# Sparse experts on one core: GpSimd's indirect writes of results without their two waits on TensorE

## The chip, the cores and the metric

The kernel runs on one core of one Trainium2 chip. The metric is the device time of one execution in microseconds (us). A core has five engines with one instruction stream each: TensorE (PE in the profile: matmuls and transposes), VectorE (DVE), ScalarE (ACT), GpSimd (POOL) and SyncE (SP, which here only starts transfers). They synchronize with counting semaphores: an instruction adds to a counter when it is done, and another engine waits for a value of it.

## The reference, cut to what matters

Eight residual blocks follow each other, an attention and a feed-forward block in each of four layers, on a tensor of 4 x 256 tokens of 256 features. The change touches the last block alone, a mixture of 64 experts of which each token takes 8:

```python
router_logits = x @ gate_w
routing_weights, selected = jax.lax.top_k(router_logits, K)        # K = 8 of E = 64
routing_weights = jax.nn.softmax(routing_weights, axis=-1)
...
gate = jax.lax.ragged_dot(hidden_sorted, gate_proj_w, group_sizes)  # H = 256 -> I = 96
up = jax.lax.ragged_dot(hidden_sorted, up_proj_w, group_sizes)
down = jax.lax.ragged_dot(jax.nn.silu(gate) * up, down_proj_w, group_sizes)
unsort = jnp.argsort(order)
out = down[unsort].reshape(-1, K, h)
out = jnp.sum(out * routing_weights[..., None], axis=1)
```

## The kernel before, in words

Ahead of this block the kernel computes the other seven, and then `head()` the routing, in which GpSimd scatters each token's row (features, choices, weights) into the slots of its eight experts in HBM, `slots_in`, with 64 indirect writes at L3327. The sparse experts run in `few()` (from L3584). They are `ns` = 58 experts, numbers 4 to 61, each with `CAP` = 192 slots. Experts are taken in pairs `j`: a pair has 384 slots, loaded by one transfer `xe<-slots_in` as three rows for each of 128 partitions. All arithmetic is fp32 split into two parts, so each product is three matmuls (`mm3`, L351 to L353).

TensorE runs one loop of steps, one expert in each: in step k come the 12 matmuls of expert k-7 for gate and up (`tensor_up`), the 6 of expert k-11 for down (`tensor_down`) and 3 transposes that turn half of a pair's rows (`tensor_turn`, L3667). Each of the three ends with an addition to a semaphore, called TensorE's report in what follows: `up`, `down` and `xt` (the trace's `normed_T`). The other engines run the same loop behind it, each instruction with a wait:

- ScalarE: the gate's Silu `sg` (L3742, waits `up`), the cast `x7h` of the turned rows (L3747, waits `xt`), the result copies `ye` out of PSUM with the routing weight as scale (L3757, waits `down`), the cast `h7h` (L3762) and the cast `w7h` of weights (L3145).
- VectorE: the low parts `x7l` (L3785), `h7l` (L3791) and `w7l` (L3150, two SBUF inputs), gate times up `h` (L3824), and every two pairs five small operations (`row_meta`) that make the target rows `di` and scales `wd`.
- GpSimd: the indirect writes, below.

A pair yields three chunks q = 3j, 3j+1, 3j+2 of 128 result rows of 256 values (one copy in the first expert's step, two in the second's), 87 chunks in all. `ye` has `NY` = 8 buffers used in turn; ScalarE copies into one only after its last write has landed. For each chunk GpSimd issues one indirect DMA (L3885) that writes the 128 rows to their places in `rows_out`. GpSimd makes the transfer's descriptors itself, which is the busy time of these rows; the data move later. Before each write it waits for the copy (`ye.at(q + 1)`), every sixth time for `row_meta`, and for one of TensorE's reports: the middle chunk of a pair for `up` of step 2j+7, the first and third for `xt` of step 2j+10 and 2j+11, all capped at 58.

After the last writes SyncE loads the eight result rows of each token in four parts (`rw<-rows_out`, 2 MB each), as the writes that they need land. Meanwhile TensorE computes experts 62 and 63 densely; TensorE, GpSimd and VectorE add up the eight copies, and the output is stored.

Of the kernel before, what the change touches and what calls it, by code (L numbers as in the profile page):

```python
# [3583 lines left out]
def few(nc, io, m, sig):  # L3584
# [5 lines left out]
    T, V, A, G, S, B = nc.tensor, nc.vector, nc.scalar, nc.gpsimd, nc.sync, m.B  # L3590
    w7, prev, last = m.weights, m.x, m.xlast
    ns, nl = LAST - FIRST, 2 * (E7 - LAST)
# [3 lines left out]
    up, gate, hid, hidh, hidl, down = dense.up, dense.gate, dense.hid, dense.hidh, dense.hidl, dense.down  # L3596
    xld = [sig(f"load{8 + s}" if s < 4 else f"ld_rows{s}", 16 * -(-ns // (2 * NX))) for s in range(NX)]
    xt, xh, xl, ye = [sig(n, c) for n, c in (
        ("normed_T", ns), ("normed_T_hi", ns), ("normed_T_lo", ns), ("rows_out_sbuf", chunks))]
# [8 lines left out]
    def dense_done(t):  # L3608
        return x.at(4 * (nl - 2 + t // 4) + t % 4 + 1)
# [260 lines left out]
    def gpsimd():  # L3870
        G.wait_ge(*prev.at(8 * FIRST))
        for n in range(3):
            for to in (m.h7h[n], m.h7l[n]):
                G.memset(to[:, CAP:512 - CAP].bitcast(F32), 0.0).then_inc(gap.sem, 1)
        G.wait_ge(*m.cleared.at(16 * 8))
        for q in range(chunks):
            if q % 6 == 0:
                G.wait_ge(*meta.at(5 * (q // 6) + 5))
            G.wait_ge(*ye.at(q + 1))
            j, i = divmod(q, 3)  # L3880
            if i == 1:
                G.wait_ge(*up.at(min(ns, 2 * j + 7)))
            else:
                G.wait_ge(*xt.at(min(ns, 2 * j + (10 if i == 0 else 11))))
            G.indirect_dma_start(  # L3885
                out=m.buf_out, out_offset=bass.IndirectOffsetOnAxis(ap=m.di7[:, q:q + 1], axis=0),
                in_=m.ye7[q % NY][:], in_offset=None, bounds_check=NONE - 1,
                oob_is_err=False).then_inc(ysc[q % NY].sem, 16)

        for n in (3, 2, 1):  # L3890
            gpsimd_sum(n)
        G.wait_ge(*redg.at(5))
        G.wait_ge(*dense_done(3))
        G.tensor_tensor(m.X[:, by_gpsimd, :], m.X[:, by_gpsimd, :], m.rw7[3][:, by_gpsimd, 0, :],
                        ALU.add).then_inc(xg.sem, 1)
        gpsimd_sum(0)
        G.wait_ge(*redg.at(6))
        G.wait_ge(*xg.at(1))
        G.tensor_tensor(m.X[:, by_gpsimd, :], m.X[:, by_gpsimd, :], m.rw7[0][:, by_gpsimd, 0, :],
                        ALU.add).then_inc(xg.sem, 1)  # L3900

    def gpsimd_sum(n):
        r, had = m.rw7[n], m.rw7[3]
        G.wait_ge(*rld[n].at(16))
        G.tensor_tensor(r[:, by_gpsimd, 0, :], r[:, by_gpsimd, 0, :], r[:, by_gpsimd, 1, :],
                        ALU.add).then_inc(redg.sem, 1)
        if n in (1, 2):
            G.wait_ge(*redg.at(6 - 2 * n))
            G.tensor_tensor(had[:, by_gpsimd, 0, :], had[:, by_gpsimd, 0, :], r[:, by_gpsimd, 0, :],
                            ALU.add).then_inc(redg.sem, 1)  # L3910

    return {"tensor": tensor, "scalar": scalar, "vector": vector, "gpsimd": gpsimd, "sync": sync}


# [206 lines left out]
```

## Time and profile before

| what | value |
|---|---|
| times of 3 runs | 687.09, 688.85, 689.16 us, median 688.85 us |
| profiled execution, own time | 688.87 us |
| its span in the trace | 687.1 us |
| busy: PE, DVE, ACT, POOL | 90%, 74%, 62%, 55% of the span |
| sparse experts' writes, first to last start | 517.4 to 655.5 us |
| 87 indirect writes (L3885), busy | 93.0 us |

The profiled execution's time is 1.8 us above its span, and 0.02 us from the median. The page lists groups of instructions as "line engine operation out<-in"; "[idle <-X]" behind a row of a timeline is the time that the engine stood idle just before, and what the profile takes to have ended that. Ends of TensorE's rows are modelled. "issue" means that nothing the profile sees was waited for, "remote" that the releaser's record is not in it.

### The profile page before, as it was taken

The numbers are of one execution on the slowest core, as the hardware profiler recorded it, in microseconds if no ns is written. First come the engines' busy times: TensorE is split into PE (matmuls) and PEld (weight loads), VectorE is DVE, ScalarE is ACT, GpSimd is POOL, SyncE is SP. The second block draws the span as 40 slices with busy tenths as digits, with TensorE's granted clock in tenths as the row PEclk, the third lists the DMA queues.
The fourth block names the chain that finished last, engine by engine and source line by source line (L and its number), as shares of the span: only waits on it lengthen the run. The fifth ranks groups of instructions, "written<-read, shape, count | busy, mean of one in ns | idle before, by whom it ended". The sixth has DMA issues, their size and how long they took to land.

```text
span 687.1 us, 14178 instructions
## 1 busy us (share of the span) xinstructions
PE 617.3 (90%) x4950; PEld 511.4 (74%) x4950; DVE 509.3 (74%) x1498; ACT 426.8 (62%) x1149; POOL 377.4 (55%) x531
## 2 busy tenths in 40 slices
PE   4998989898899889989999999898899999989793
PEld 3977868775589845677888778666699989979662
DVE  6494589989856778685558788738788888878367
ACT  3635578849644478777766656452358978888420
POOL 6615848964600226334543878665506666766654
PEclk9999999999999999999999999998999999999898
DMA  8998113100110050049100212533458878885493
GB/s 312 328 284 275 73 57 124 64 1 1 21 31 1 1 229 1 1 146 367 60 1 10 77 56 80 184 133 109 144 181 280 283 259 298 301 268 175 142 369 124
DMA packets 47682, 100.49 MB, mean 146 GB/s; under 512 B 7381, under 2 KB 27942, under 8 KB 46228
## 3 DMA queue, kind: packets, MB, share of 16 engines
q1 hardware_dynamic: 40356, 82.33, 35.7%
q0 software_dynamic: 7248, 17.18, 6.8%
q8 instruction: 42, 0.69, 0.4%
q14 instruction: 36, 0.29, 0.1%
HBM read 60.04 MB, written 43.12 MB: 150 GB/s over the span
## 4 chain that ended last, share of the span: by engine, by line
PE 48%; DVE 24%; ACT 11%; POOL 8%; issue 6%; another core or an unknown queue 2%; DMA 0%; DVEq 0%; POOLq 0%; ACTq 0%
PE bank L351 10%; PE bank L353 9%; PE bank L352 9%; PE bank L2670 3%; PE bank L2642 3%; PE bank L3667 3%; DVE st L384 2%; PE bank L2660 2%; POOL hl L1240 2%; ACT p6n L2706 2%; DVE HN L404 2%; DVE sc6n L2751 1%; ACT ye L3757 1%; DVE X L3464 1%
## 5 line engine op out<-in xcount | busy, mean ns | idle before, releaser
L3885 POOL DMA_INDIRECT rows_out<-ye,di x87 | 93.0, 1069 | 58.0 <-issue 21.1
L3327 POOL DMA_INDIRECT slots_in<-row,si x64 | 65.4, 1022 | 28.1 <-issue 16.1
L2706 ACT ACTIVATE p6n<-sc6n,mn6n 128x128 f32<-128x128 f32 x128 | 50.3, 395 | 38.2 <-DVE mn6n L2751 35.8
L2809 POOL TENSOR_SCALAR p6n<-p6n,ri6n 128x128 f32<-128x128 f32 x120 | 44.1, 385 | 47.4 <-DVE ri6n L2765 47.1
L351 PE MATMUL bank<-x7h,w7h 128*96 128x192 f32 x232 | 62.2, 268 | 6.6 <-DVE h L3824 3.9
L353 PE MATMUL bank<-x7h,w7l 128*96 128x192 f32 x232 | 58.6, 252 | 0.1
L352 PE MATMUL bank<-x7l,w7h 128*96 128x192 f32 x232 | 58.6, 253 | 0.0
L351 PE MATMUL bank<-w7h,h7h 96*128 96x256 f32 x164 | 49.8, 304 | 9.2 <-ACT ye L3757 5.1
L398 POOL TENSOR_TENSOR rs<-ve,neghalf 128x2 f32<-128x2 f32 x32 | 23.3, 729 | 60.3 <-DVE ve L392 60.0
L3150 DVE TENSOR_TENSOR w7l<-w7f,w7h 128x640 fp32r<-128x640 f32 x60 | 49.4, 823 | 3.8 <-issue 1.5
L353 PE MATMUL bank<-w7h,h7l 96*128 96x256 f32 x164 | 47.5, 290 | 0.4 <-issue 0.4
L3145 ACT CAST w7h<-w7f 128x640 fp32r<-128x640 f32 x64 | 47.6, 746 | 0.0
L352 PE MATMUL bank<-w7l,h7h 96*128 96x256 f32 x164 | 47.3, 288 | 0.2 <-issue 0.2
L351 PEld LDWEIGHTS bank<-x7h,w7h 128*96 128x96 f32 x232 | 37.5, 162 | 11.0 <-issue 6.6
L3757 ACT ACTIVATE ye<-bank,wd 128x256 f32<-128x256 f32 x87 | 39.0, 489 | 4.1 <-PE bank L353 2.9
L351 PEld LDWEIGHTS bank<-w7h,h7h 96*128 96x128 f32 x164 | 32.0, 195 | 12.8 <-issue 8.2
L2751 DVE CUSTOM_DVE_ANT_0 sc6n<-bank,nm 128x128 f32<-128x128 f32 x128 | 29.2, 284 | 13.8 <-PE bank L2642 13.7
L352 PEld LDWEIGHTS bank<-x7l,w7h 128*96 128x96 f32 x232 | 37.7, 162 | 0.3 <-issue 0.3
L353 PEld LDWEIGHTS bank<-x7h,w7l 128*96 128x96 f32 x232 | 37.5, 162 | 0.3 <-issue 0.3
L3747 ACT CAST x7h<-bank 128x384 fp32r<-128x384 f32 x58 | 27.9, 484 | 15.0 <-PE bank L3667 11.9
L2670 PE MATMUL bank<-Bw,op 128*128 128x256 f32 x128 | 36.9, 413 | 0.0
L3785 DVE TENSOR_TENSOR x7l<-bank,x7h 128x384 fp32r<-128x384 f32 x58 | 31.6, 547 | 6.7 <-ACT x7h L3747 5.1
(475 smaller groups left out, 2213.3 us busy)
## 6 DMA issues: line engine op xcount, KB each, us to landing
w7f<-in_w SPq DMA_DIRECT2D x64, 320.0 KB
xe<-slots_in SPq DMA_DIRECT2D x29, 432.0 KB
slots_in<-zt SPq DMA_DIRECT2D x7, 1728.0 KB, 19.4
rows_out<-zt SPq DMA_DIRECT2D x8, 1024.0 KB, 10.8
rw<-rows_out SPq DMA_DIRECT2D x4, 2048.0 KB
w0raw<-in_w SPq DMA_DIRECT2D x3, 768.0 KB
wo<-in_w_o SPq DMA_DIRECT2D x1, 2048.0 KB
raw<-in_w SPq DMA_DIRECT2D x2, 704.0 KB
```

Source lines behind the costliest of these rows:

```text
L351: T.matmul(out, lh, rh, start=first, stop=False, **kw)
L352: T.matmul(out, lh, rl, start=False, stop=False, **kw)
L353: return T.matmul(out, ll, rh, start=False, stop=last, **kw)
L2670: i = T.matmul(B[7][:, h * 256:h * 256 + 256], m.op6[k % 2][:, h * 128:h * 128 + 128], m.Bw[:, p, :], start=(p == 0 and h == 0), stop=(p = ...
L2706: a = A.activation(m.p6n[q % 5][:, i, :], m.sc6n[q % 3][:, i, :], ACT.Exp, bias=m.mn6n[q % 5][:, i:i + 1], scale=-1.0, accum_out=m.su6n[q ...
L2751: v = V.tensor_tensor_reduce(out=m.sc6n[q % 3][:, 2 * s + h, :], in0=B[2 + s][:, h * 128:h * 128 + 128], in1=m.nm6[:, 2 * (q // 8) + h, 0: ...
L2809: a = G.tensor_scalar(p, p, m.ri6n[q % 5][:, i:i + 1], 1.0, ALU.mult, ALU.mult)
L3145: A.copy(self.high(e)[:], self.whole(e)).then_inc(self.hi.sem, 1)
L3150: V.tensor_tensor(self.low(e)[:], self.whole(e), self.high(e)[:].bitcast(F32), ALU.subtract).then_inc(self.lo_v.sem, 1)
L3327: G.indirect_dma_start(out=m.buf_in, out_offset=bass.IndirectOffsetOnAxis(ap=m.si7[:, t, j:j + 1], axis=0), in_=m.row7[:, t, :], in_offset ...
L3757: A.activation(m.ye7[q % NY][:], out_bank(q), ACT.Copy, scale=m.wd7[:, 0, q:q + 1]).then_inc(ye.sem, 1)
L3885: G.indirect_dma_start(out=m.buf_out, out_offset=bass.IndirectOffsetOnAxis(ap=m.di7[:, q:q + 1], axis=0), in_=m.ye7[q % NY][:], in_offset= ...
```

## The change

GpSimd's two alternative waits on TensorE's reports are removed. What stays ahead of a write is the wait for its own copy and, every sixth time, for `row_meta`.

```diff
             G.wait_ge(*ye.at(q + 1))
-            j, i = divmod(q, 3)
-            if i == 1:
-                G.wait_ge(*up.at(min(ns, 2 * j + 7)))
-            else:
-                G.wait_ge(*xt.at(min(ns, 2 * j + (10 if i == 0 else 11))))
             G.indirect_dma_start(
                 out=m.buf_out, out_offset=bass.IndirectOffsetOnAxis(ap=m.di7[:, q:q + 1], axis=0),
```

No instruction of TensorE, ScalarE, VectorE or SyncE moves; lines behind it are five lower. On GpSimd, in the middle of the stage (chunks 38 to 43), the rows before are these; `rows_out_sbuf` is the semaphore of the copies `ye`, `normed_T` that of the turns `xt`:

```order
L3885 DMA rows_out<-ye_458,di_465 8192x256 [waits normed_T,rows_out_sbuf]
L3885 DMA rows_out<-ye_459,di_465 8192x256 [waits normed_T,rows_out_sbuf]
L3885 DMA rows_out<-ye_452,di_465 8192x256 [waits up,rows_out_sbuf]
L3885 DMA rows_out<-ye_453,di_465 8192x256 [waits normed_T,rows_out_sbuf]
L3885 DMA rows_out<-ye_454,di_465 8192x256 [waits normed_T,rows_out_sbuf,row_meta]
L3885 DMA rows_out<-ye_455,di_465 8192x256 [waits up,rows_out_sbuf]
```

And with the change:

```order
L3880 DMA rows_out<-ye_458,di_465 8192x256 [waits rows_out_sbuf]
L3880 DMA rows_out<-ye_459,di_465 8192x256 [waits rows_out_sbuf]
L3880 DMA rows_out<-ye_452,di_465 8192x256 [waits rows_out_sbuf]
L3880 DMA rows_out<-ye_453,di_465 8192x256 [waits rows_out_sbuf]
L3880 DMA rows_out<-ye_454,di_465 8192x256 [waits rows_out_sbuf,row_meta]
L3880 DMA rows_out<-ye_455,di_465 8192x256 [waits rows_out_sbuf]
```

The writes keep their order and number; each loses its wait on TensorE and keeps the one on ScalarE's copy.

## Rows read from the trace of the kernel before

**Rows 1.** The page's chain that ended last, by engine, share of the span.
```profile
PE 48%; DVE 24%; ACT 11%; POOL 8%; issue 6%; another core or an unknown queue 2%; DMA 0%; DVEq 0%; POOLq 0%; ACTq 0%
```
**Rows 2.** Windows: us; PE, PEld, DVE, ACT, POOL busy; PE clock; DMA share; GB/s.
```profile
517.00:632.00 115.00, 107.83 (x1000) 102.59 (x999) 95.76 (x250) 97.73 (x261) 75.00 (x71) 1.00 0.82 272
...
645.00:655.00 10.00, 9.26 (x39) 7.66 (x40) 1.47 (x4) 4.76 (x12) 6.80 (x7) 0.70 0.72 254
```
**Rows 3.** Waits in 520 to 632: engine, line, releaser; total us, times, longest.
```profile
POOL rows_out L3885 <- PE bank L3667: 13.5, 11, 1.7
POOL rows_out L3885 <- PE bank L353: 8.3, 6, 1.7
ACT x7h L3747 <- PE bank L3667: 7.8, 10, 1.9
...
ACT sg L3742 <- PE bank L353: 4.5, 5, 1.5
```
**Rows 4.** The page's group of the indirect writes: busy, mean ns, idle before.
```profile
L3885 POOL DMA_INDIRECT rows_out<-ye,di x87 | 93.0, 1069 | 58.0 <-issue 21.1
```
**Rows 5.** Timeline of 578 to 593, GpSimd: start, us, row, [idle before <- releaser].
```profile
580.21 0.98 POOL L3885 DMA_INDIRECT rows_out<-ye,di  x1 [0.30 <-issue]
582.93 0.98 POOL L3885 DMA_INDIRECT rows_out<-ye,di  x1 [1.75 <-PE bank L3667]
584.22 1.56 POOL L3885 DMA_INDIRECT rows_out<-ye,di  x1 [0.30 <-DVE wd L3815]
...
590.25 0.98 POOL L3885 DMA_INDIRECT rows_out<-ye,di  x1 [0.30 <-issue]
592.61 0.98 POOL L3885 DMA_INDIRECT rows_out<-ye,di  x1 [1.38 <-PE bank L3667]
```
**Rows 6.** Timeline of 578.5 to 593, ScalarE.
```profile
579.58 0.84 ACT L3757 ACTIVATE ye<-bank,wd 128x256 f32<-128x256 f32 x2
...
582.13 0.33 ACT L3742 ACTIVATE sg<-bank 96x192 f32<-96x192 f32 x1 [0.85 <-PE bank L353]
582.72 0.48 ACT L3757 ACTIVATE ye<-bank,wd 128x256 f32<-128x256 f32 x1
...
591.81 0.33 ACT L3742 ACTIVATE sg<-bank 96x192 f32<-96x192 f32 x1 [1.51 <-PE bank L353]
592.39 0.48 ACT L3757 ACTIVATE ye<-bank,wd 128x256 f32<-128x256 f32 x1
```
**Rows 7.** Timeline of 588.4 to 589, TensorE: the last matmul of a `tensor_up`.
```profile
588.57 0.25 PE L353 MATMUL bank<-x7h,w7l 128*96 128x192 f32 x1
```
**Rows 8.** Timeline of 508.7 to 509.3, ahead of the first write: TensorE and ScalarE.
```profile
508.86 0.26 PE L353 MATMUL bank<-x7h,w7l 128*96 128x192 f32 x1
...
509.15 0.33 ACT L3742 ACTIVATE sg<-bank 96x192 f32<-96x192 f32 x1 [0.60 <-PE bank L353]
```
**Rows 9.** Timeline of GpSimd: the first write, and the stage's last part.
```profile
517.43 1.00 POOL L3885 DMA_INDIRECT rows_out<-ye,di  x1 [11.53 <-ACT ye L3757]
...
631.87 0.98 POOL L3885 DMA_INDIRECT rows_out<-ye,di  x1 [1.27 <-PE bank L353]
...
635.02 0.98 POOL L3885 DMA_INDIRECT rows_out<-ye,di  x1 [0.30 <-issue]
...
646.37 1.07 POOL L3885 DMA_INDIRECT rows_out<-ye,di  x1 [2.32 <-ACT ye L3757]
```
**Rows 10.** Timeline around 645, ScalarE and TensorE; and 516.96, ScalarE.
```profile
516.96 0.84 ACT L3757 ACTIVATE ye<-bank,wd 128x256 f32<-128x256 f32 x2
...
645.12 0.84 ACT L3757 ACTIVATE ye<-bank,wd 128x256 f32<-128x256 f32 x2 [1.15 <-remote]
...
645.74 0.55 PE L351 MATMUL bank<-w7h,h7h 96*128 96x256 f32 x1 [3.42 <-ACT ye L3757]
```
**Rows 11.** Timeline of GpSimd in the scatter ahead of the stage.
```profile
484.71 0.96 POOL L3327 DMA_INDIRECT slots_in<-row,si  x1 [0.30 <-issue]
```
**Rows 12.** Timeline of VectorE around 584.2.
```profile
584.10 0.83 DVE L3150 TENSOR_TENSOR w7l<-w7f,w7h 128x640 fp32r<-128x640 f32 x1
```

## The prediction

> **What bounds the kernel now.** I read the page first. The chain that ended last is TensorE for 48% of the span and GpSimd for 8% [rows 1], an average over eight blocks, so the change is priced in its own stage. There, from 517 to 632 us, TensorE's rows fill 107.83 of 115.00 us at the full granted clock, ScalarE's 97.73, VectorE's 95.76, GpSimd's 75.00 [rows 2]. So TensorE is nearest to the bound, and at most 115.00 - 107.83 = 7.17 us can be had from its gaps. One step of TensorE serves one expert and 1.5 chunks: from the first write to the 73rd 517.43 to 635.02, 117.59 us, pass [rows 9], which is 117.59/72 = 1.633 us per write or 2.45 us per step.
>
> Next I read who waits. The waits view gives GpSimd 17 waits on TensorE, 13.5 + 8.3 = 21.8 us, and ScalarE waits on TensorE as well, 7.8 us in the casts and 4.5 us in the gates [rows 3]. I followed one report of those. The last matmul of a gate-and-up group ends at 588.57 + 0.25 = 588.82 [rows 7]; the gate of ScalarE that waits for it starts at 591.81, after an idle 1.51 us [rows 6]: 2.99 us late. Ahead of the first indirect write the same pair is 508.86 + 0.26 = 509.12 and 509.15 [rows 8]: 0.03 us. What differs in between is GpSimd. Its writes follow each other at 0.30 us; at 581.19 (580.21 + 0.98) and 591.23 (590.25 + 0.98) it stops to wait [rows 5], and ScalarE, idle until then, goes on at 582.13 and 591.81 [rows 6], 0.94 and 0.58 us after these ends. I read this so: while GpSimd makes descriptors without a break, TensorE's reports reach the others late, and they get through when GpSimd stands still. This is read from coincidence; no row shows the path of a report. It comes in a cycle: 582.93 to 592.61, 9.68 us for six writes, 1.613 each [rows 5].
>
> **What the change removes.** Two thirds of the writes lose a wait for `xt` and one third one for `up`. The instructions themselves cost nothing that shows: gaps between writes with both waits already met are 0.30 us (the write at 635.02 [rows 9]), and in the scatter ahead of the stage, where every second row has no wait listed, the gaps from 480.60 to 487.24 are 0.30 too [rows 11], which shows one of the six. So 0 us, and no gain there. No transfer moves in the order of its queue, and no instruction of another engine. The writes may go out earlier: 1.75 - 0.30 = 1.45 us at 582.93. Nobody is waiting for that: the waits view of the stage has no row in which ScalarE waits for a transfer, so the eight `ye` buffers come free in time already. The loads of the sums wait for the last writes, and the dense experts, sums and stores behind the stage shift with its end, one to one.
>
> **What goes with it: the pauses.** At 581.19 GpSimd has two copies in hand (579.58 + 0.84 = 580.42 [rows 6]) and stands for 1.75 us [rows 5]. In the changed kernel it starts on them at 581.49 and is through at 581.49 + 2 x 1.37 - 0.30 = 583.93, with 1.069 us for a mean write [rows 4] and the 0.30 gap, 1.37. By my reading the reports which woke ScalarE at 582.13 then come 0.58 to 0.94 us after 583.93, at 584.5 to 584.9: 2.4 to 2.7 us later. Then GpSimd pauses only where it has no copy left. Such a pause is the sum of three pieces. From the end of the last write to ScalarE's first instruction it is 0.58 to 0.94 us; from there to its next copy 591.81 to 592.39, 0.58, or 582.13 to 582.72, 0.59 [rows 6]; from a copy's start to the write of it 517.43 - 516.96 = 0.47 at the least and 646.37 - 645.12 = 1.25 at the most [rows 9, 10]. That is 1.63 to 2.78 us. The one pause for a copy inside the stage was 2.32 us, at 646.37 [rows 9]; I take it.
>
> How many writes fit between two pauses? The paced cycle has six [rows 5]. The stage's last part shows the unpaced kind: from chunk 72 on, the write at 635.02, the waits for turns stand at their cap of 58 and no row up to 643.07 has a pause, so from 631.87 to 646.37 nine writes run in 14.50 us, 1.611 each, and the pause for a copy ends it [rows 9]. But that run began with a paced stretch behind it, with copies in hand, and a run after a dry pause won't. I take seven, nearer to six than to nine. The period per write is then 1.37 + 2.32/7 = 1.70 us against 1.633 now, and for the 72 writes that were paced (1.701 - 1.633) x 72 = +4.9 us. The sum: 688.87 (the profiled execution, 687.1 of span and 1.8 around it; the median is 688.85, so no correction) + 4.9 = 693.8, **694 us**.
>
> The ends: nine writes and the shortest pause give 1.37 + 1.63/9 = 1.551, -5.9 us, 683.0; six and the longest give 1.37 + 2.78/6 = 1.833, +14.4 us, 703.3.
>
> **Two smaller terms.** A write that begins while VectorE makes `w7l` is longer: `w7l` runs from 584.10 for 0.83 us [rows 12], and the write at 584.22 takes 1.56 us in place of 0.98 [rows 5]. All excess over 0.98 is 93.0 - 87 x 0.98 = 7.7 us [rows 4], 0.09 us per write. Writes that start by no step of TensorE will hit `w7l` more or less often; from none to twice as often is -6.4 to +6.4 us for 72 writes if all of it were on the path. I take no change, since the number of `w7l` stays. The Trainium skill has a rule for this ("SBUF — State Buffer", Who interferes with whom): a VectorE instruction with two SBUF inputs contends with a GpSimd instruction that reads SBUF, and whichever issues first keeps the shared ports to its end. The trace agrees, with 584.22's 1.56 us; by this rule the change is a risk, with the 6.4 us as its worst.
>
> The other is the clock. In 645 to 655 the granted clock is 0.70 [rows 2], so it is at 1.2 GHz in place of 2.4 for about 0.6 of these 10 us, after TensorE had stood for 3.42 us [rows 10]. In the stage it is 1.00. Were a pause to grow to such a stand, it costs at most half of 6, 3 us, each time; one or two fit into the range.
>
> **Rivals.**
> *No change, 688.5 us.* The pause changes its cause but not the cycle: with the stage's last part as the pattern, nine writes and 2.32 us, the period is 1.37 + 2.32/9 = 1.628, -0.4 us. For it: 1.611 and 1.613 us per write are the same in the unpaced and the paced part [rows 5, 9]. Against it: those nine writes used up a stock of copies. It also holds if the reports are not late at all and TensorE's modelled ends are too early by 3 us; then GpSimd's starts matter to nobody, and 688.9 stays. Against that: 0.03 us in [rows 8] with the same model. The Trainium skill would side with this second way ("SBUF — State Buffer", Who interferes with whom): at the ports of SBUF, TensorE and ScalarE never wait on anyone. The 2.99 us of [rows 6, 7] do not fit it unless reports are another matter than ports; by that rule the time is 688.9.
>
> *Faster, 681.7 us.* Without a place in the step GpSimd stays close behind ScalarE, and its natural breaks let the reports through before they pile up. TensorE's work is 107.83/115.00 x 2.45 = 2.30 us a step [rows 2], GpSimd's 1.5 x 1.37 = 2.06, so GpSimd would have a break of 2 x 0.24 = 0.48 us in each two steps, with three writes between. If breaks of that length are enough, TensorE's gaps close: -7.17 us. The point from which it decides is the break that releases a report: 0.58 to 0.94 us in [rows 5, 6], above 0.48. That is against it; for it is that the 17 pauses cost GpSimd 21.8 us in which copies lie ready [rows 3, 6].
>
> *The change does nothing because its waits don't bind:* excluded by the 17 pauses.
>
> **How the numbers follow.** Slower by my cycle 0.58, no change 0.25, faster 0.17. The likeliest is 694 us. A measurement of this kernel tells about 0.3%, 2.1 us, from no change; the borders are 686.8 and 690.9. A cycle of eight writes (1.37 + 2.32/8 = 1.660, +1.9 us) counts as no change and is in the 0.25. The range goes from 685 to 704: it holds all of no change, nearly all of slower (the upper end 703.3, the two smaller terms, or two half-clock spells), and a weak form of faster; outside are some 0.13 of faster and 0.05 of a clock that falls again and again. The likeliest case's own range is 690.9 to 704.
>
> **What would show it.** Right: GpSimd's waits on TensorE are gone and those on `ye` take their place, at 1.6 to 2.8 us each, with runs of six to nine writes at 0.30 us gaps; the gates and casts of ScalarE idle longer than now, in fewer and longer waits (4.5 and 7.8 us), each ending within 1 us of the end of GpSimd's last write; TensorE's busy share between the first and the 73rd write falls below 94%; the first-to-73rd time is near 122.5 us. Seven writes is the weakest step: eight gives no change. The prediction is wrong if ScalarE's waits shrink while GpSimd's breaks are under 0.5 us, as then breaks of that length suffice, or if reports are as late as now with GpSimd idle.

## The result and the profile after

The changed kernel takes 693.1 us, median of 16 runs (688.12 to 700.95), the kernel before 687.59 us in 16 runs on the same chips (685.98 to 691.32). The ratio is 1.0071 with a 95% interval of 1.0047 to 1.0094: slower by 0.71%, 4.9 us of 687.59 (3.2 to 6.5). The ratio leaves out the two slowest runs of the changed kernel, 698.50 and 700.95 us, which were in the slow state; with them the medians lie 5.5 us apart. The profiled execution took 692.33 us with a span of 690.5, 3.4 us over the span before.

The page's group of the writes and the window that answers to the first of [rows 2]:

```profile
L3880 POOL DMA_INDIRECT rows_out<-ye,di x87 | 91.6, 1053 | 61.9 <-ACT ye L3757 31.7
```

```profile
517.00:637.00 120.00, 109.16 (x1012) 103.84 (x1011) 95.98 (x250) 97.68 (x262) 75.54 (x72) 1.00 0.79 262
```

The engines' busy times in the stage are nearly those of before, in 5 us more: TensorE's share falls from 107.83/115.00 = 94% to 109.16/120.00 = 91%. The first write starts at 516.31 and the 73rd at 637.79, 121.48 us or 1.687 per write, against 117.59 and 1.633 [rows 9]. The span's 3.4 us are these 3.9, less 1.1 by which the first write is earlier, and 0.6 more behind the 73rd.

In these two executions the loss is not spread evenly. The first 36 writes take 59.82 us against 58.92 before, 0.90 more; the second 36 take 2.99 more. Their windows, before and after, with the same 504 matmuls:

```profile
576.35:635.02 58.67, 54.23 (x504) 51.53 (x503) 48.45 (x127) 49.53 (x133) 38.55 (x36) 1.00 0.77 255
```

```profile
576.13:637.79 61.66, 54.26 (x504) 51.58 (x503) 48.56 (x126) 49.28 (x134) 38.30 (x36) 1.00 0.75 248
```

The waits in 520 to 637 (engine, line, releaser; total us, times, longest), answering to [rows 3]:

```profile
POOL rows_out L3880 <- ACT ye L3757: 18.7, 18, 2.7
...
ACT x7h L3747 <- PE bank L3667: 13.3, 14, 1.8
POOL rows_out L3880 <- DVE wd L3815: 9.8, 7, 1.6
PEld bank L351 <- DVE w7l L3150: 9.3, 11, 1.0
...
ACT x7h L3747 <- remote: 6.4, 6, 1.4
...
PE bank L351 <- DVE w7l L3150: 4.4, 7, 0.7
...
ACT sg L3742 <- remote: 2.6, 1, 2.6
```

GpSimd's 21.8 us of waits on TensorE are gone, and 18.7 + 9.8 = 28.5 us of waits for copies stand in their place. The profile puts the 9.8 down to VectorE's `wd`, because that ended last before the write, but it is the `wd` of the next six chunks. For the write at 556.14 below, `row_meta` was complete with the `di` that ended at 548.20, and its copy ended at 554.83 + 0.48 = 555.31:

```profile
548.04 0.16 DVE L3818 TENSOR_TENSOR di<-wd,xe 128x6 uint32<-128x6 f32 x1
```

```profile
554.83 0.48 ACT L3757 ACTIVATE ye<-bank,wd 128x256 f32<-128x256 f32 x1
```

ScalarE waits longer for turns (13.3 us where it was 7.8). Up to about 581 us the stage runs in one cycle, here its GpSimd rows:

```profile
556.14 0.98 POOL L3880 DMA_INDIRECT rows_out<-ye,di  x1 [1.36 <-DVE wd L3815]
557.91 1.07 POOL L3880 DMA_INDIRECT rows_out<-ye,di  x1 [0.79 <-ACT ye L3757]
559.28 0.98 POOL L3880 DMA_INDIRECT rows_out<-ye,di  x1 [0.30 <-issue]
560.57 0.98 POOL L3880 DMA_INDIRECT rows_out<-ye,di  x1 [0.30 <-issue]
562.34 1.17 POOL L3880 DMA_INDIRECT rows_out<-ye,di  x1 [0.79 <-ACT ye L3757]
563.82 0.98 POOL L3880 DMA_INDIRECT rows_out<-ye,di  x1 [0.31 <-issue]
566.14 0.98 POOL L3880 DMA_INDIRECT rows_out<-ye,di  x1 [1.34 <-DVE wd L3815]
```

Six writes take 566.14 - 556.14 = 10.00 us, where they took 9.68 [rows 5]. GpSimd stops three times, for 1.36, 0.79 and 0.79 us, where it stopped once for 1.38. The 0.79 is the price of waiting for a copy: it is ScalarE's end of the copy to the write's start, and a copy that is ready costs a gap of 0.30. The write behind the 1.36 starts 0.83 us after its copy's end, so all three are waits for a copy. From 581 us on, where most of the loss is, the cycle breaks up. There are runs of up to six writes, and the stop behind the longest is

```profile
610.15 1.07 POOL L3880 DMA_INDIRECT rows_out<-ye,di  x1 [2.73 <-ACT ye L3757]
```

The reports are late here as well. One turn of TensorE, and the cast that waits for it:

```profile
561.50 0.49 PE L3667 MATMUL bank<-ident,xe 128*128 128x128 f32 x3
```

```profile
564.45 0.48 ACT L3747 CAST x7h<-bank 128x384 fp32r<-128x384 f32 x1 [1.43 <-PE bank L3667]
```

The turn's rows end at 561.99, and the cast starts at 564.45, 2.46 us later, though ScalarE stood idle for the last 1.43 of them. At 564.45 GpSimd is in the middle of a write, 563.82 to 564.80, so this report did not come in a stop. Of the 20 casts for which ScalarE stood idle in 520 to 637 (the 14 and 6 above), 19 start while a write runs. From the late cast the delay goes on to VectorE and TensorE:

```profile
564.96 0.56 DVE L3785 TENSOR_TENSOR x7l<-bank,x7h 128x384 fp32r<-128x384 f32 x1 [1.05 <-issue]
...
566.94 0.35 DVE L3824 TENSOR_TENSOR h<-bank,sg 96x192 f32<-96x192 f32 x1
```

```profile
567.43 0.30 PE L351 MATMUL bank<-x7h,w7h 128*96 128x192 f32 x1 [0.71 <-DVE w7l L3150]
```

`x7l` needs the cast, `h` stands behind it in VectorE's order and ends at 567.29, and TensorE's next gate-and-up group, which waits for that `h`, starts 0.14 us later. The profile names `w7l`, but by the kernel's code the `w7l` of this group's expert is made two steps earlier, while every gate-and-up group before which TensorE stood idle for over 0.1 us starts some 0.15 us behind an `h`. So the lateness comes round to TensorE.

### The profile page after: what moved, and what is told of

Same layout as the page of the kernel before. It is cut to its first block, busy times and chain, and to the rows that moved or that the text cites. A ratio compares the mean times of both kernels' runs of the same rounds, so it can differ in the third digit from the quotient of the medians.

```text
span 690.5 us, 14105 instructions
## 1 busy us (share of the span) xinstructions
PE 618.0 (89%) x4950; PEld 512.0 (74%) x4950; DVE 508.5 (74%) x1498; ACT 426.3 (62%) x1149; POOL 373.3 (54%) x531
## 4 chain that ended last, share of the span: by engine, by line
PE 48%; DVE 23%; ACT 11%; POOL 8%; issue 7%; another core or an unknown queue 3%; DMA 0%; DVEq 0%; POOLq 0%; ACTq 0%
PE bank L351 10%; PE bank L353 9%; PE bank L352 8%; PE bank L2670 4%; PE bank L2642 3%; PE bank L3667 2%; PE bank L2660 2%; DVE st L384 2%; POOL hl L1240 2%; ACT p6n L2706 2%; ACT w7h L3145 2%; DVE HN L404 2%; ACT ye L3757 1%; PE bank L2650 1%
## 5 line engine op out<-in xcount | busy, mean ns | idle before, releaser
L3880 POOL DMA_INDIRECT rows_out<-ye,di x87 | 91.6, 1053 | 61.9 <-ACT ye L3757 31.7
```

Source lines behind the costliest of these rows:

```text
L3880: G.indirect_dma_start(out=m.buf_out, out_offset=bass.IndirectOffsetOnAxis(ap=m.di7[:, q:q + 1], axis=0), in_=m.ye7[q % NY][:], in_offset= ...
```

## The experiments

Two questions are asked: is it GpSimd's descriptor-making that makes the reports late, and if so, what did the removed waits do about it?

### Taking the writes away from GpSimd

```diff
 (SyncE's loop, step k, p = k - 12; GpSimd's loop over the chunks is taken out)
+            S.wait_ge(*ye.at(q + 1))
+            S.dma_start(m.buf_out[(86 - q) * 94:(86 - q) * 94 + 94, :], m.ye7[q % NY][0:94]).then_inc(
+                ysc[q % NY].sem, 16)
```

> The 87 indirect writes of GpSimd are taken out; SyncE writes 94 rows of each copy with a direct transfer to fixed places of rows_out instead, so the sum of each token's eight rows is not the reference's. Bytes moved and all waits of the other engines stay; GpSimd has no work in the stage. Theory (GpSimd's making of descriptors holds back TensorE's reports): ScalarE's gates and casts start within 0.1 us of TensorE's rows throughout the stage, the step falls from 2.42 us (before) and 2.49 us (after) to the 2.15 us that it has ahead of the first write, so 48 steps give about -13 us against before: 674 to 677 us. Rival A (the moved data, or the chip's memory, slow the stage): the step stays at 2.4 us, 686 to 690 us. Rival B (the late reports are an error of modelled ends): the lateness of 2 us stays in the rows.

```diff
 (the same, and on GpSimd for each chunk)
+            G.wait_ge(*ye.at(q + 1))
+            G.tensor_tensor(m.zt[:], m.zt[:], m.zt[:], ALU.add).then_inc(busy.sem, 1)
```

> As the kernel with SyncE's direct writes (same part of the computation replaced, the sums not the reference's), but GpSimd gets an addition of 128x288 values in SBUF for each of the 87 copies, behind the wait for that copy, so it is busy about 0.8 us in the place of each write. Theory (it is the descriptors): reports stay on time and the step near 2.15 us, 674 to 679 us. Rival (any instruction of GpSimd, or its share of SBUF, holds the reports): they are late as before, step 2.4 us or more, 686 us or more.

They took 788.97 and 787.37 us, ratios 1.1461 (1.1412 to 1.1511) and 1.1438 (1.1391 to 1.1485): neither theory's number. The waits of the first one, 520 to 720:

```profile
ACT ye L3764 <- DMA rows_out<-ye: 47.8, 45, 1.9
...
ACT w7h L3145 <- DMA w7f<-in_w: 43.9, 22, 2.0
PEld bank L3674 <- DMA xe<-slots_in: 37.6, 20, 2.1
```

SyncE's writes, each with its wait, stand in one row with the loads of weights and slots, and every engine now waits for transfers. The stage as a whole is bound by something else, and the expectations miss because they did not follow the moved writes through SyncE's queue. Until the queue falls behind, though, the two runs do answer. Their windows of 516 to 530 us, in which SyncE's writes already go out, the run with GpSimd's additions second:

```profile
516.00:530.00 14.00, 14.00 (x141) 14.00 (x140) 12.70 (x34) 13.13 (x36) 0.00 (x0) 1.00 0.49 166
```

```profile
516.00:530.00 14.00, 14.00 (x140) 14.00 (x139) 13.83 (x34) 13.20 (x36) 6.56 (x10) 1.00 0.50 169
```

TensorE has no gap in either. And in the first run's waits view of 516 to 720 ScalarE waits for no gate, and for turns only this:

```profile
ACT x7h L3754 <- PE bank L3674: 0.3, 2, 0.2
```

So rows that another engine writes make no report late.

### Three kinds of chunk in one execution

```diff
 (the changed kernel, m1)
+            if 18 <= q < 42:
+                G.memset(m.zt[:, q:q + 1], 0.0).then_inc(passed.sem, 1)
+                continue
...
 (chunks 42 to 65)
-                in_=m.ye7[q % NY][:], in_offset=None, bounds_check=NONE - 1,
+                in_=m.ye7[q % NY][:], in_offset=None, bounds_check=0,
```

> The changed kernel with three kinds of chunk, so that one execution shows them side by side. Chunks 18 to 41: no write, GpSimd only sets one column of a tile. Chunks 42 to 65: the indirect write has the bound 0, so GpSimd still goes through its 128 rows, but nearly all are dropped and almost no data move. Others: as ever. The rows of chunks 18 to 65 are left out of the sums. Theory (descriptor-making holds TensorE's reports): in the first stretch, after two steps, ScalarE's casts and copies start within 0.1 us of TensorE's rows and the step is 2.15 us; in the second, writes still take about 1 us each, reports are 1.5 to 2.5 us late again and the step is 2.4 us or more. Rival A (data that move hold it): both stretches at 2.15 us and on time. Rival B (lateness is an error of modelled ends, and the step is set by something else): lateness of 2 us in both, 2.4 us.

```diff
 (the changed kernel, m2, chunks 18 to 41, then 42 to 65)
+                G.tensor_tensor(m.zt[:], m.zt[:], m.zt[:], ALU.add).then_inc(passed.sem, 1)
...
-                in_=m.ye7[q % NY][:], in_offset=None, bounds_check=NONE - 1,
+                in_=m.ye7[q % NY][0:64], in_offset=None, bounds_check=NONE - 1,
```

> The changed kernel with three kinds of chunk. Chunks 18 to 41: no write, GpSimd adds 128x288 values in SBUF instead, about 0.8 us each. Chunks 42 to 65: the indirect write covers 64 of the 128 rows. The rows left out are missing from the sums. Theory (descriptor-making): first stretch on time, step 2.15 us although GpSimd is busy a third or more of it; second stretch: the write is shorter than 0.98 us if its time goes by rows, GpSimd stands longer, the step lies between 2.15 and 2.45 us. Rival (any work of GpSimd, or its share of SBUF): first stretch late by 1 us or more and at 2.35 us or more.

There is one execution of each, so they are read by their stretches and not by their times (689.31 and 687.89 us). The stretch without writes, in the first kernel: its windows row, then turns of TensorE and a cast.

```profile
556.00:578.00 22.00, 22.00 (x217) 22.00 (x216) 19.87 (x55) 21.25 (x58) 1.57 (x16) 1.00 0.79 258
```

```profile
563.36 0.49 PE L3673 MATMUL bank<-ident,xe 128*128 128x128 f32 x3
...
569.79 0.49 PE L3673 MATMUL bank<-ident,xe 128*128 128x128 f32 x3
```

```profile
563.88 0.48 ACT L3753 CAST x7h<-bank 128x384 fp32r<-128x384 f32 x1
```

TensorE has no gap, three steps take 569.79 - 563.36 = 6.43 us, 2.14 each, and the cast starts 0.03 us after the turn's end at 563.85. In the second kernel GpSimd adds in SBUF instead:

```profile
556.00:578.00 22.00, 22.00 (x218) 22.00 (x216) 21.78 (x55) 21.31 (x58) 13.47 (x16) 1.00 0.79 250
```

Its GpSimd is busy 13.47 of 22 us. The changed kernel, in the same window, has a GpSimd that is no busier:

```profile
556.00:578.00 22.00, 19.70 (x181) 18.41 (x180) 18.05 (x47) 18.55 (x51) 13.41 (x14) 1.00 0.83 278
```

13.41 us of descriptor-making leave TensorE 19.70 of 22, and 13.47 us of additions leave it all 22. So it is not GpSimd's being busy, nor additions in SBUF. And it is not the data: in the first kernel's second stretch almost all rows are dropped. The queue of GpSimd's writes in 596 to 616 (packets, MB, share), first in this kernel, then in the changed one:

```profile
q0 software_dynamic: 577, 0.01, 1.8%
```

```profile
q0 software_dynamic: 528, 0.92, 13.2%
```

Yet there a turn that ends at 596.32 + 0.49 = 596.81 is followed by its cast only at 599.64, 2.83 us late:

```profile
599.64 0.48 ACT L3753 CAST x7h<-bank 128x384 fp32r<-128x384 f32 x1 [1.18 <-PE bank L3673]
```

In 556 to 578, where no write ran, the casts had started 0.03 to 0.09 us after their turns. The lateness came back some 5 us after the first write, at 585. What makes reports late is thus the indirect write on GpSimd; whether its descriptor-making or the small packets that it sends even for dropped rows, these runs do not separate. The third thing is what a write costs, here the summary rows (min/median/max in ns) of the dropped rows in the first kernel and of half the rows in the second:

```profile
L3893 POOL DMA_INDIRECT rows_out<-ye,di x24: 978/982/1590, 580.5 to 618.2; - x24
```

```profile
L3895 POOL DMA_INDIRECT rows_out<-ye,di x24: 905/908/1470, 580.4 to 621.1; - x24
```

A dropped row costs as much as a written one, and 64 rows in place of 128 save 0.07 us of 0.98. I had thought that half the rows would leave GpSimd standing longer; TensorE had 25.04 of 28 us in 584 to 612, against 26.05 with all rows dropped and 24.19 in the changed kernel, too close to read a gain from one execution each.

### Which of the removed waits matters

Three kernels with a part of the waits, each against the kernel before on its own chip:

```diff
 (b_up: middle chunks only; b_six: q % 6 == 4 in place of i == 1)
             if i == 1:
                 G.wait_ge(*up.at(min(ns, 2 * j + 7)))
-            else:
-                G.wait_ge(*xt.at(min(ns, 2 * j + (10 if i == 0 else 11))))
 (b_xt: the others only)
-            if i == 1:
-                G.wait_ge(*up.at(min(ns, 2 * j + 7)))
-            else:
+            if i != 1:
                 G.wait_ge(*xt.at(min(ns, 2 * j + (10 if i == 0 else 11))))
```

> The kernel before with a third of the removed waits: only the middle chunk of a pair waits, for the gate-and-up report; the waits for turns are gone. Theory (what matters is one long pause of GpSimd per few writes, which the middle chunk's wait alone can make, so that GpSimd keeps a stock of copies and the report-to-write delay of 0.77 us is not paid at each dry stop): 0 to +2 us against before, 687 to 690 us. Rival (each wait keeps its own write out of a harmful place of the step): two thirds of the loss, +3 to +4 us, 691 to 692 us.

> The kernel before with two thirds of the removed waits: the first and third chunk of a pair wait for the turns' report, the middle one only for its copy. With the waits for gate-and-up alone the loss had been 0.3% (+2.4 us). Theory (one pause with copies in hand per cycle is what is needed, whichever report ends it): 0 to +2.5 us against before, 687 to 691 us. Rival (it is the middle chunk's wait that makes the cycle): as after, +4 to +6 us, 692 to 694 us.

> The kernel before with one wait in six writes: only the middle chunk of each second pair waits for its gate-and-up report, the chunk at which the long stops of before stand in the middle of the stage. Theory (one stop with copies in hand per cycle makes the cycle): as the kernel with all gate-and-up waits, which lost 0.3%: 0 to +3 us, 688 to 691 us. Rival (each write's own wait counts): near after, +4.5 us or more, 692 us or more.

| kernel | waits kept | ratio to before (95%) |
|---|---|---|
| changed | none | 1.0071 (1.0047 to 1.0094) |
| b_up | gate-and-up, 1 in 3 | 1.0031 (1.0006 to 1.0055) |
| b_xt | turns, 2 in 3 | 1.0034 (0.9993 to 1.0074) |
| b_six | gate-and-up, 1 in 6 | 1.0024 (0.9996 to 1.0053) |

Each part keeps half to two thirds of what all the waits give, by the middle of its interval, and one wait in six writes is not told apart from one in three. That speaks for one stop per cycle and against a place for each write. The intervals of the last two include no change, so the order among the three stays open.

Moving the waits by one step:

```diff
 (b_early; b_late has 2 * j + 8 and 11, 12)
-                G.wait_ge(*up.at(min(ns, 2 * j + 7)))
+                G.wait_ge(*up.at(min(ns, 2 * j + 6)))
-                G.wait_ge(*xt.at(min(ns, 2 * j + (10 if i == 0 else 11))))
+                G.wait_ge(*xt.at(min(ns, 2 * j + (9 if i == 0 else 10))))
```

> The kernel before, each wait for TensorE's report one step earlier (gate-and-up of 2j+6, turns of 2j+9 and 2j+10). Theory (the wait helps as it makes GpSimd stop while it still has copies, and go on in the moment in which the held reports get through): a report of the step before is out sooner, so fewer waits bind, GpSimd's stock of copies shrinks and more stops end with a copy: between before and after, +1 to +4 us, 689 to 692 us. Rival (any place in TensorE's step keeps the writes apart from the rest): as before, within 1 us.

> The kernel before, each wait one step later (gate-and-up of 2j+8, turns of 2j+11 and 2j+12). Theory (as for one step earlier): GpSimd holds 1.5 copies more and stops still end with a report: as before or better, 685 to 689 us, so long as the eight buffers last. Rival (the stock uses up the buffers, ScalarE waits for a landed write and the cycle becomes that of the waits on VectorE, 1.8 us per write): +8 us or more, 696 us or more.

Ratios 1.0063 (1.0041 to 1.0085) and 1.0041 (1.0008 to 1.0073). One step earlier is not told apart from no wait at all, and the waits view of 520 to 640 fits that:

```profile
POOL rows_out L3885 <- ACT ye L3757: 18.7, 17, 2.8
...
POOL rows_out L3885 <- DVE wd L3815: 13.3, 8, 2.1
POOL rows_out L3885 <- PE bank L353: 2.0, 1, 2.0
POOL rows_out L3885 <- PE bank L3667: 0.6, 2, 0.3
```

The waits are all there, but met when GpSimd comes to them: 2.6 us in place of 21.8 [rows 3], and the waits for copies (the two rows with `ye` and `wd`) are at least those of the changed kernel. One step later they bind, 20.0 us in the same window, and it is slower than before all the same, against my expectation: a larger stock of copies did not make it faster. Why stays open.

### A stop that ends with something else

```diff
 (b_dve: VectorE's h and x7l of one link further down, in place of TensorE's reports)
-                G.wait_ge(*up.at(min(ns, 2 * j + 7)))
+                G.wait_ge(*hid.at(min(ns, 2 * j + 6)))
-                G.wait_ge(*xt.at(min(ns, 2 * j + (10 if i == 0 else 11))))
+                G.wait_ge(*xl.at(min(ns, 2 * j + (9 if i == 0 else 10))))
 (a_three: the changed kernel)
-            G.wait_ge(*ye.at(q + 1))
+            G.wait_ge(*ye.at(q + 3 if q % 3 == 0 else q + 1))
```

> The kernel before, but each write waits for VectorE's instruction one link further down the same chain in place of TensorE's report: the middle chunk for gate times up of step 2j+6, the others for the low part of the turned rows of step 2j+9 and 2j+10. Theory (any wait that makes GpSimd pause with copies in hand serves): within 2 us of before, 686 to 690 us, step 2.42 us. Rival (it must be TensorE's own report, since only that ends in the moment in which reports get through): as after, 691 to 694 us, step 2.49 us.

> The changed kernel, but the first write of a pair waits until all three copies of its pair are there, so that GpSimd writes three at a time and pauses once per pair in place of three times per two pairs. No wait on TensorE. Theory (the dry stops of 0.79 us are too short for the held reports and each costs GpSimd 0.47 us more than a gap of 0.30; one longer stop lets the reports through): two dry stops of six gaps less per two pairs, step 2.35 to 2.45 us, 683 to 690 us, at least 3 us below after. Rival (a wait that ends with a copy always comes after the reports got through, so each stop is long, as with the waits on VectorE, 1.8 us per write): slower than after, 695 us or more.

Ratios 1.0174 (1.0129 to 1.0219) and 1.0191 (1.0148 to 1.0235): both slower than the changed kernel, and my theory that any stop with copies in hand serves fell. GpSimd with the waits on VectorE:

```profile
562.68 1.52 POOL L3885 DMA_INDIRECT rows_out<-ye,di  x1 [2.65 <-DVE x7l L3785]
...
573.53 1.52 POOL L3885 DMA_INDIRECT rows_out<-ye,di  x1 [2.67 <-DVE x7l L3785]
```

Six writes without a stop, then 2.67 us: 573.53 - 562.68 = 10.85 us. The stop lasts until a report has come, ScalarE has cast, VectorE has subtracted, and GpSimd has started: each link is added to it. With three copies at a time it is 3.50 us once (561.27); there the granted clock in 517 to 637 is 0.91, so a part of this kernel's loss is the clock's. The waits on TensorE's own reports end a stop with a shorter chain: 1.38 and 1.75 us in [rows 5].

Last, a stop that ends by itself:

```diff
 (a_rest: the changed kernel; after each third write of chunks 18 to 41, one in six of 42 to 65)
+                G.tensor_tensor(m.zt[:], m.zt[:], m.zt[:], ALU.add).then_inc(rested.sem, 1)
```

> The changed kernel, without any wait on TensorE, but with rests of GpSimd in two stretches: for chunks 18 to 41 it adds 128x288 values in SBUF (0.85 us, work that was seen to hold nothing) behind each third write, for chunks 42 to 65 behind one write in six. Theory (a stop of GpSimd's descriptor-making of about 1.1 us lets the held reports through, whatever ends it, and a rest that ends by itself saves the 0.8 us from a report to the next write): in the second stretch the step is at or below the 2.42 us of before and 0.08 us or more below the 2.50 us of after; in the first, GpSimd's own work of 6 x 1.28 + 2 x 1.15 = 10.0 us per four steps is the bound, 2.5 us. All in all 1 to 2 us below after. Rival (it must be a stop with copies in hand behind it, which rests alone do not make): both stretches at 2.5 us or more, as after or slower.

As a whole 1.0101 (1.0067 to 1.0135). The stretches came out the other way round. First stretch and second (windows, columns as in [rows 2]):

```profile
546.00:578.00 32.00, 30.52 (x290) 29.43 (x289) 27.99 (x72) 28.84 (x78) 26.15 (x25) 1.00 0.84 276
```

```profile
598.00:622.00 24.00, 18.74 (x156) 18.27 (x156) 16.07 (x40) 15.56 (x41) 16.12 (x16) 0.86 0.65 219
```

The changed kernel has 28.92 and 20.62 us of TensorE in these windows, the kernel before 30.87 and 21.58. With a rest behind each third write, 0.7 us of addition, the stretch is nearly as full as before, without any wait on TensorE. With one in six TensorE once stood still and went on at half clock:

```profile
603.41 0.45 PE L351 MATMUL bank<-x7h,w7h 128*96 128x192 f32 x1 [4.53 <-issue]
603.65 0.36 PE L352 MATMUL bank<-x7l,w7h 128*96 128x192 f32 x1
```

In 603.4 to 607 the granted clock is 0.50, the lower of the two levels. What TensorE stood for is in VectorE's rows:

```profile
601.45 0.27 DVE L3806 TENSOR_TENSOR own<-xe,my 128x48 f32<-128x48 f32 x1 [4.27 <-remote]
...
602.92 0.34 DVE L3826 TENSOR_TENSOR h<-bank,sg 96x192 f32<-96x192 f32 x1
```

GpSimd issued six writes without a stop, from 594.21 to 601.60. `own`, the first of the five small operations, waits for a turn that ends at 595.51 and starts 5.94 us later; `h` stands behind it in VectorE's order, and TensorE starts 0.15 us after the end of `h`. It is a late report again. So in this one execution a stop works without a wait if it comes often enough, and I had the rate wrong; rests over the whole stage were not tried.

## Why the prediction came out right, point by point, and where it did not

- *The sign and the time.* 694 us was forecast, +4.9 on the way, and 693.1 us came, with a ratio worth 4.9 us; the range of 685 to 704 holds it. The first-to-73rd time was to be near 122.5 us and is 121.48. The size is right in part by luck, as the next point and the cycle show.
- *The sum.* It counts one gap too many. The stop of 2.32 us is all of the idle time before a write, so it takes the place of one gap of 0.30, and seven writes with one stop are 1.37 + (2.32 - 0.30)/7 = 1.66 us each: +1.8 us and 690.7 us, which the forecast itself counts as no change. By the same correction its ends come down by 2 to 4 us; the measured time stays inside.
- *Reports are late while GpSimd makes descriptors.* Read from coincidence then, and shown now: 2.14 us per step and 0.03 us from turn to cast without writes or with additions in their place, up to 2.83 us late again with writes whose rows are dropped. The other half of this step, that reports get through when GpSimd stands still, failed: in the changed kernel 19 of 20 awaited casts start inside a write, and some in the kernel before (563.42 inside the write from 562.73 to 563.71). The cast at 564.45 is within 1 us of a write's end, 0.94 after 563.51, as the forecast asked, but the next write was already running. What lets a report through stays open, and with it how the removed waits helped. Whether the report or the matmul itself is late, the runs don't tell, since the ends of TensorE's rows are modelled.
- *The cycle: seven writes at 1.37 and one stop of 2.32.* This step failed for the first half of the stage. There the changed kernel does not run on until nothing is left and then stop for long. It stops three times in six writes, for 0.79, 0.79 and 1.36 us, with runs of one to three. Two errors cancelled: more stops than forecast, and shorter ones; 10.00/6 = 1.667 us per write against the forecast 1.70 and 1.613 before. In the second half the rate is the forecast one, 61.66/36 = 1.713, but with 11 stops of 0.78 to 2.73 us in 36 writes and runs of one to six, not with one stop in seven. I had read the run's length from stretches with a stock of copies, paced or just behind one, and a kernel without a stock has its copies one by one. A cycle of the kind I priced exists: with the waits on VectorE, 10.85/6 = 1.81 us, near my upper end of 1.833.
- *ScalarE idles longer, in fewer and longer waits.* Longer, yes, for the turns: 13.3 us and 14 waits against 7.8 and 10. But not fewer, and the gates' 4.5 us went down to one wait of 2.6.
- *What costs nothing.* The gap of a ready write stayed 0.30 us, and ScalarE waited for no transfer. Long writes became fewer, not more (6 of the first 73 took 1.28 us or more, 12 before): the mean went from 1069 to 1053 ns, 1.4 us for all 87, on an engine that then stood idle. My value of no change was near enough, and the risk by the Trainium skill's rule on VectorE's two SBUF inputs ("SBUF — State Buffer", Who interferes with whom) did not come about.
- *The rivals.* "No change" is out by the interval, whose lower end is 1.0047. Its second way, by which nobody depends on GpSimd's starts, fell with the stretches without descriptors. The Trainium skill's rule ("SBUF — State Buffer", Who interferes with whom) that TensorE and ScalarE never wait on anyone is a rule on SBUF's ports. The trace agrees as far as ports go: GpSimd's additions in SBUF took nothing from TensorE, 22.00 of 22 us. Indirect writes did, 19.70 of 22, by another way. "Faster" asked whether natural breaks of 0.48 us would let the reports through; they are 0.79 us and the casts stay up to 2.46 us late. The 7.17 us of gaps that this rival would have closed are real: without descriptors TensorE has none.
- *The clock.* It stayed at 1.00 in the stage of the changed kernel, 517 to 637. In some experiments it did not: it is 0.97 in that window with rests, 0.91 with three copies at a time, and 0.99 with the waits on VectorE and with waits one step earlier.

## What to carry to other kernels

A wait that seems to do nothing but delay may be what keeps an engine's breaks in the right place, though how these waits do it is argued here and not shown: before it is taken out, look at what its end releases, and whether the break will come anyway and where. An engine that comes dry pays the wait's delay at each item (0.79 us here against 0.30 for one in stock), so an early start is no gain by itself. And when indirect writes run beside TensorE, compare the end of TensorE's rows with the start of what waits for them, with and without writes, before the idle time is put down to TensorE. The releaser that a profile names can also be one that merely ended last: `wd` and `w7l` here had long been there for the instruction that waited, which only the kernel's code tells.

## What the runs showed that I had not expected

- An indirect write's time goes hardly by its rows: 0.98 us for 128, 0.91 for 64, and 0.98 where nearly all rows are dropped.
- GpSimd's additions in SBUF, 13.47 us in a window of 22, hold nothing of TensorE's, while about the same time of indirect writes costs it about a tenth.
- The same waits one step earlier are worth no more than none (1.0063 and 1.0071), and one step later also less than in their place (1.0041).
- Direct writes in SyncE's queue among its loads cost a hundred microseconds.
